# Second experts of a two-layer block: state kept with tokens on partitions

## The edit

The state of the second experts is held with tokens on partitions. The input is transposed once per half and normed with bn_stats and bn_aggr on VectorE; the gate, scale and shift of the modulation are spread into rows once, in the second attention. In each item, mean and variance come from bn_stats and bn_aggr, the normed state is transposed once, and the up product takes it as before. The router multiplies the normed state, and its logits are scaled back with the deviation and the mean. In the down product the activations are the stationary operand, so that the output has tokens on partitions. There the gate is one number per partition; the bias b2 is loaded as rows (1 MB) and added by VectorE, as are the experts. The output is written as (tokens, channels). The semaphores of the other norms are merged, with the same order of work.

```diff
+    def dve_stats(self, dve, turn, h, src):
+        dve.bn_stats(self.stats[:, h, :], src).then_inc(self.measured, 1)
+        dve.wait_ge(self.measured, 3 * turn + 1)
+        dve.bn_aggr(self.mv[:, h, :], self.stats[:, h, :]).then_inc(self.measured, 1)
+        dve.wait_ge(self.measured, 3 * turn + 2)
+        dve.tensor_scalar(self.plus_eps[:, h, :], self.mv[:, h, 1:2], EPS, None, ALU.add).then_inc(self.measured, 1)
...
+    def dve_apply(self, dve, turn, h, src, dst):
+        dve.wait_ge(self.rooted, turn + 1)
+        dve.tensor_scalar(dst, src, self.mv[:, h, 0:1], self.rstd[:, h, 0:1], ALU.subtract, ALU.mult)\
+           .then_inc(self.applied, 1)
...
+    def pe_turn(self, pe, i):
+        pe.wait_ge(self.norm.applied, self.item_turn(i) + 1)
...
+        pe.transpose(self.t_ps[i % HALVES], self.xn[:, i % HALVES, :], self.k.ident).then_inc(self.t_done, 1)
...
     def dve_first(self, dve, i):
-        self.norms[i % HALVES].dve_scale(dve, at_item(i), self.normed(i))
-        self.scale_x(dve, E1 * i).then_inc(self.xe_first, 1)
+        dve.wait_ge(self.t_done, i + 1)
+        self.scale_x(dve, E1 * i, self.t_ps[i % HALVES]).then_inc(self.xe_first, 1)
...
+        dve.tensor_copy(self.xt[:, i % HALVES, :], self.t_ps[i % HALVES]).then_inc(self.t_out, 1)
...
-            mm = pe.matmul(self.y_ps[g % 2][:, 0:P], self.w[:, i // HALVES, e, F1 + P * fc:F1 + P * fc + P],
-                           self.hid[:, g % self.HS, fc, :], start=(fc == 0), stop=(fc == FC1 - 1))
+            mm = pe.matmul(self.y_ps[g % 2][:, 0:P], self.hid[:, g % self.HS, fc, :],
+                           self.w[:, i // HALVES, e, F1 + P * fc:F1 + P * fc + P], start=(fc == 0), stop=(fc == FC1 - 1))
...
-    def pe_comb(self, pe, i):
-        pe.wait_ge(self.r.comb_ready, i + 1)
-        since(pe, self.comb_out, i)
-        for e in range(E1):
-            mm = widen(pe, self.k, self.comb_ps[i][:, P * e:P * e + P], self.r.comb[:, i % HALVES, e:e + 1])
-        mm.then_inc(self.comb_done, 1)
...
+    def dve_bias(self, dve, g):
...
+        so_far = self.state(i) if e == 0 else self.acc
+        dve.scalar_tensor_tensor(self.acc, self.b2[:, l, e, :], self.r.comb[:, h, e:e + 1], so_far, ALU.mult, ALU.add)\
+           .then_inc(self.biased, 1)
...
     def dve_weigh(self, dve, g):
...
+            dst = self.acc if e < E1 - 1 else self.state(i + HALVES)
+            dve.scalar_tensor_tensor(dst, y, comb, self.acc, ALU.mult, ALU.add).then_inc(self.tw_done, 1)
```

The order of GpSimd and of TensorE in an item:

```diff
+        for nxt in range(2, ITEMS):
+            e1.norm.pool_root(pool, e1.item_turn(nxt), nxt % HALVES)
+            e1.pool_later(pool, E1 * nxt + 1)
+            e1.r.exp(pool, nxt)
+            e1.pool_later(pool, E1 * nxt + 2)
+            e1.pool_later(pool, E1 * nxt + 3)
...
             e1.pe_up(pe, g)
-            if more and e == 1:
-                e1.pe_mean(pe, i + 1)
             if more and e == 2:
-                norms[(i + 1) % HALVES].pe_wide(pe, at_item(i + 1))
-
+                e1.pe_turn(pe, i + 1)
+            if more and e == 3:
+                e1.pe_logits(pe, i + 1)
             if g > E1:
                 e1.pe_down(pe, g - 1)
-            if e == 1:
-                e1.pe_comb(pe, i)
-            if more and e == 1:
-                norms[(i + 1) % HALVES].pe_var(pe, at_item(i + 1))
```

The order of VectorE in an item (lines of expert e handle g - 1 first):

```diff
             if e == 0:
...
                 e1.dve_weigh(dve, g - 1)
-                e1.dve_finish(dve, i - 1)
...
+                if more:
+                    e1.dve_stats(dve, nxt)
+                e1.r.weights(dve, i)
             if e == 1:
                 if more:
-                    e1.dve_center(dve, nxt)
-                    e1.r.find_best(dve, nxt)
-                    norms[nxt % HALVES].dve_eps(dve, at_item(nxt))
-                    e1.r.take_pair(dve, nxt)
+                    e1.dve_apply(dve, nxt)
                 e1.dve_weigh(dve, g - 1)
...
             if e == 3:
                 e1.dve_weigh(dve, g - 1)
                 if more:
-                    e1.r.weights(dve, nxt)
+                    e1.dve_logits(dve, nxt)
+                    e1.r.find_best(dve, nxt)
+                    e1.r.take_pair(dve, nxt)
+                    e1.r.mark_pair(dve, nxt)
```

More of the change, by code:

```diff
@@ L55 @@
 FC1 = F1 // P
-ROUTER = 3 * E1 + E1 * FC1
+ROUTER = 2 * E1 + E1 * FC1
 NPAR = ROUTER + 2 * E1
@@ L149, in __init__, with modulated @@
         self.plus_eps, self.rstd = k.sb(f"var_plus_eps{half}", [P, 1]), k.sb(f"rstd{half}", [P, 1])
-        (self.mean_done, self.centered, self.squared, self.var_done, self.eps_added, self.rooted, self.wide_done,
-         self.normed, self.modulated) = (k.sem(f"norm{half}_{n}") for n in (
-             "mean", "centered", "squared", "var", "eps", "rooted", "wide", "normed", "modulated"))
+        self.sums, self.steps, self.rooted = (k.sem(f"norm{half}_{n}") for n in ("sums", "steps", "rooted"))
+    def modulated(self, at):
+        return 5 * at + 5
     def bank(self, at):
@@ L189, in pe_wide @@
         pe.wait_ge(self.rooted, at + 1)
-        widen(pe, self.k, self.bank(at)[:, 2 * P:3 * P], self.rstd).then_inc(self.wide_done, 1)
+        widen(pe, self.k, self.bank(at)[:, 2 * P:3 * P], self.rstd).then_inc(self.sums, 1)
     def dve_scale(self, dve, at, dst):
-        dve.wait_ge(self.wide_done, at + 1)
-        dve.tensor_tensor(dst, dst, self.bank(at)[:, 2 * P:3 * P], ALU.mult).then_inc(self.normed, 1)
+        dve.wait_ge(self.sums, 3 * at + 3)
+        dve.tensor_tensor(dst, dst, self.bank(at)[:, 2 * P:3 * P], ALU.mult).then_inc(self.steps, 1)
     def dve_modulate(self, dve, at, dst, layer, slot):
-        dve.wait_ge(self.normed, at + 1)
+        dve.wait_ge(self.steps, 5 * at + 4)
         scale, shift = (self.k.mod[:, layer, n:n + 1] for n in (slot + 1, slot))
[L199 to L207, removed]
+        dve.tensor_scalar(dst, dst, scale, shift, ALU.mult, ALU.add).then_inc(self.steps, 1)
+AT_A0, AT_E0, AT_A1 = range(3)
 class Router:
@@ L1126, in dve_x, with __init__, pool_root @@
         dve.scalar_tensor_tensor(x, self.qo_ps[h][:, 0:P], self.k.mod[:, 1, 2:3], x, ALU.mult, ALU.add).then_inc(self.x_done, 1)
+class TokenNorm:
+    def __init__(self, k):
+        self.k = k
+        self.stats, self.mv = k.sb("token_stats", [P, HALVES, 6]), k.sb("token_mean_var", [P, HALVES, 2])
+        self.plus_eps, self.rstd = k.sb("token_plus_eps", [P, HALVES, 1]), k.sb("token_rstd", [P, HALVES, 1])
+        self.measured, self.rooted, self.applied = (k.sem(f"token_{n}") for n in ("measured", "rooted", "applied"))
+    def dve_stats(self, dve, turn, h, src):
[4 more added lines that the diff above has]
+        dve.tensor_scalar(self.plus_eps[:, h, :], self.mv[:, h, 1:2], EPS, None, ALU.add).then_inc(self.measured, 1)
+    def pool_root(self, pool, turn, h):
+        pool.wait_ge(self.measured, 3 * turn + 3)
+        pool.tensor_tensor(self.rstd[:, h, :], self.plus_eps[:, h, :], self.k.neg_half, ALU.pow).then_inc(self.rooted, 1)
+    def dve_apply(self, dve, turn, h, src, dst):
+        dve.wait_ge(self.rooted, turn + 1)
+        dve.tensor_scalar(dst, src, self.mv[:, h, 0:1], self.rstd[:, h, 0:1], ALU.subtract, ALU.mult)\
+           .then_inc(self.applied, 1)
@@ L1129, with __init__ @@
 class Experts1:
     UPS, XS, HS = 3, 4, 3
-    def __init__(self, k, norms):
-        self.k, self.norms = k, norms
+    def __init__(self, k):
+        self.k = k
         self.r = Router(k, "r1", E1, renormalised=True)
+        self.norm = TokenNorm(k)
         self.pars = k.sb("pars", [P, LY, NPAR])
         self.w = k.e1_flat.rearrange("p (l e n) -> p l e n", l=LY, e=E1)
+        self.b2 = k.e0_place.a[:, 0:LY * E1 * P].rearrange("p (l e n) -> p l e n", l=LY, e=E1)
         later = Place(k.score_place)
-        self.hs = [k.h, later.take([P, L])]
-        self.xn = later.take([P, L])
+        self.s = later.take([P, 2, HALVES, P])
+        self.x, self.rows, self.sums = later.take([P, HALVES, P]), later.take([P, 3, P]), later.take([P, LY * E1])
+        self.xn, self.xt, self.scaled = later.take([P, HALVES, P]), later.take([P, HALVES, P]), later.take([P, P])
@@ L1149, in __init__ @@
[L1149 to L1159, removed]
+        self.rows_ps, self.x_ps = b[4], (b[3][:, 0:P], b[4][:, P:2 * P])
+        self.t_ps, self.lg = (b[0][:, 0:P], b[3][:, P:2 * P]), (b[0][:, P:P + E1], b[3][:, 2 * P:2 * P + E1])
+        self.pars_loaded, self.b2_loaded, self.w_loaded = k.sem("pars_loaded"), k.sem("e1_b2_loaded"), [k.sem(f"e1_w_loaded{l}") for l in range(LY)]
+        (self.rows_wide, self.rows_out, self.x_turned, self.entered, self.t_done, self.t_out, self.xe_first, self.xe_later,
+         self.h_done, self.gelu_done, self.down_done, self.biased, self.tw_done, self.pre_step, self.x_done, self.stored) = (
+             k.sem(f"e1_{n}") for n in ("rows_wide", "rows_out", "x_turned", "entered", "t", "t_out", "xe_first", "xe_later",
+                                        "h", "gelu", "down", "biased", "tw", "pre", "x", "stored"))
@@ L1161, in par, with state @@
+    def state(self, i):
```

(159 more changed lines are left out.)

150 lines of the change are left out of this document (59 added, 91 removed).

## The computation

```python
x = x + ga * _L1_attn_ref(h, ...)
h = _layernorm(x, axis=-1) * (1 + cb) + sb
x = x + gb * _L1_ffn_ref(h, ...)

def _moe_layer(x, rw, rb, g, b, w1, b1, w2, b2):        # 4 layers, E=4, H=128, F=512
    logits = x @ rw + rb
    vals, idx = top_k(softmax(logits), 2); vals = vals / vals.sum()
    mu = x.mean(axis=-1, keepdims=True)
    xc = x - mu
    xhat = xc * rsqrt((xc * xc).mean(axis=-1, keepdims=True) + 1e-5)
    xe = xhat[None] * g[:, None, None, :] + b[:, None, None, :]
    h = gelu(einsum('ebsh,ehf->ebsf', xe, w1) + b1)
    y = einsum('ebsf,efh->ebsh', h, w2) + b2
    expert_out = x[None] + y
    return einsum('bse,ebsh->bsh', comb, expert_out)    # comb holds vals at idx
```

## Where the time went without the edit

| what | value |
|---|---|
| median time of 3 runs | 244.56 us (244.29 to 244.59) |
| profiled execution, its own time | 243.51 us |
| its span, slowest core | 241.0 us (cores 239.8 to 241.0) |
| busy share of the span, TensorE / VectorE / ScalarE / GpSimd | 93% / 62% / 49% / 35% |
| chain that ended last, share of TensorE | 75% |
| busy from 200 to 210 us: TensorE / VectorE / ScalarE / GpSimd | 10.00 / 5.07 / 6.04 / 5.63 us |
| granted clock from 200 to 210 us | 1.00 |

### Its profile

How to read it: one execution, slowest core, us unless ns; L and a number is a source line. 1 busy time by engine, 2 the same in 40 slices (tenths; PEclk the granted TensorE clock), 3 DMA queues, 4 the chain that set the end, 5 groups by cost and what they waited for, 6 DMA issues and landing times.

```text
span 241.0 us, 5509 instructions; the slowest of 8 cores (239.8 to 241.0 us)
## 1 busy us (share of the span) xinstructions
PE 224.7 (93%) x1944; PEld 195.9 (81%) x1944; DVE 148.3 (62%) x593; ACT 117.3 (49%) x325; POOL 83.4 (35%) x139
## 2 busy tenths in 40 slices
PE   7998988897989977999999999998989999999994
PEld 7877857564866667999899888887979999999994
DVE  2576685469746799468787766983454544534432
ACT  5623143368324752111226746865634665556572
POOL 4695521006303332003102230560075456447431
PEclk9799999999999999999999999999999999999999
DMA  6879999103400299991000000000000000000000
GB/s 159 218 180 200 222 300 352 72 1 111 168 0 4 76 307 299 313 362 42 4 0 0 4 0 4 0 0 3 0 1 3 0 4 0 3 1 3 0 12 11
DMA packets 8218, 20.72 MB, mean 86 GB/s; under 512 B 1696, under 2 KB 6048, under 8 KB 7552
## 3 DMA queue, kind: packets, MB, share of 16 engines
q1 hardware_dynamic: 7472, 19.46, 27.6%
q10 hardware_dynamic: 720, 0.92, 1.5%
HBM read 17.37 MB, written 0.13 MB: 73 GB/s over the span
## 4 chain that ended last, share of the span: by engine, by line
PE 75%; DVE 10%; issue 6%; POOL 4%; ACT 4%; POOLq 0%; DVEq 0%
PE bank L1206 11%; PE bank L1232 10%; PE bank L824 8%; PE bank L595 7%; PE bank L611 4%; PE bank L131 3%; PE bank L856 3%; PE bank L138 3%; PE bank L457 3%; PE bank L502 3%; PE bank L162 2%; PE bank L730 2%; PE bank L1102 2%; PE bank L567 2%; PE bank L1071 2%
## 5 line engine op out<-in xcount | busy, mean ns | idle before, releaser
L1216 ACT ACTIVATE scores<-bank,pars 128x128 f32<-128x128 f32 x128 | 36.5, 370 | 21.8 <-PE bank L1206 21.7
L1206 PE MATMUL bank<-scores,e_w 128*128 128x128 f32 x256 | 34.6, 278 | 0.0
L1232 PE MATMUL bank<-scores,e_w 128*128 128x128 f32 x256 | 33.9, 276 | 0.0
L1206 PEld LDWEIGHTS bank<-scores,e_w 128*128 128x128 f32 x256 | 31.1, 192 | 0.5 <-POOL scores L1186 0.2
L1232 PEld LDWEIGHTS bank<-scores,e_w 128*128 128x128 f32 x256 | 31.0, 192 | 0.0
L186 POOL TENSOR_TENSOR rstd<-var_plus_eps,neg_half 128x1 f32<-128x1 f32 x16 | 8.8, 551 | 60.1 <-DVE var_plus_eps L181 60.1
L824 PE MATMUL bank<-qk,e_w 128*128 128x128 f32 (+1 forms) x192 | 26.0, 278 | 0.0
L1255 DVE SCALAR_TENSOR_TENSOR scores<-bank,pars,scores 128x128 f32<-128x128 f32 x32 | 11.2, 350 | 21.4 <-PE bank L1232 17.5
L824 PEld LDWEIGHTS bank<-qk,e_w 128*128 128x128 f32 (+1 forms) x192 | 22.9, 182 | 0.7 <-issue 0.3
L595 PE MATMUL bank<-e_w,mlp_w 128*128 128x256 f32 (+4 forms) x88 | 20.7, 357 | 3.0 <-DVE e_w L582 1.6
L833 ACT ACTIVATE rope_parts<-bank 128x256 f32<-128x256 f32 (+1 forms) x24 | 9.1, 380 | 26.9 <-PE bank L824 22.2
(11 more groups left out here) (167 smaller groups left out, 462.9 us busy)
## 6 DMA issues: line engine op xcount, KB each, us to landing
e_w<-in_e_w SPq DMA_DIRECT2D x4, 2048.0 KB, 19.7
e_w<-in_e_w SPq DMA_DIRECT2D x4, 960.0 KB, 11.8
e_w<-kerple_shifted SPq DMA_DIRECT2D x2, 1024.0 KB, 11.8
a_w<-in_a_w SPq DMA_DIRECT2D x1, 1041.0 KB, 8.0
e_w<-in_w_qk SPq DMA_DIRECT2D x4, 256.0 KB, 6.7
e_w<-kerple_shifted SPq DMA_DIRECT2D x2, 256.0 KB, 3.9
w_v_o<-in_w_v SPq DMA_DIRECT2D x1, 512.0 KB, 15.0
w_v_o<-in_w_o SPq DMA_DIRECT2D x1, 512.0 KB, 4.7
```

Of the source, the lines that this page charges most:

```text
L1206: mm = pe.matmul(self.h_ps[g % self.UPS][:, P * fc:P * fc + P], self.w[:, i // HALVES, e, P * fc:P * fc + P], self.xe[:, g % self.XS, :], ...
L1216: op = act.activation(self.hid[:, g % self.HS, fc, :], self.h_ps[g % self.UPS][:, P * fc:P * fc + P], ACT.Gelu, bias=self.par(i // HALVES, ...
L1232: mm = pe.matmul(self.y_ps[g % 2][:, 0:P], self.w[:, i // HALVES, e, F1 + P * fc:F1 + P * fc + P], self.hid[:, g % self.HS, fc, :], start= ...
```

## A guess before measuring

TensorE was taken to set the last stage's pace. Gains of 4.2 (six items), 0.4 (last item), 0.5 and 1.3 us (first item) make 6.4, plus 0.4 for less waiting: 6.8 us, so 237.8 us, range 235.3 to 240.6.

## Measured

New time over old: 0.9911, so faster.

The changed kernel takes 242.67 us (median, 242.46 to 242.71) where the one before takes 244.44 us in the same comparison: 1.77 us less, a ratio of 0.9911 with a 95% interval of 0.9886 to 0.9936. The forecast was 237.8 us. Of the kernels in the experiments two (fill and late) had one run each disturbed by a slower state of the chip, and their other runs are given.

The account below looks back on a forecast made before the run.

Parts of the forecast that it names:

- TensorE sets the pace of the items: Last stage: an item takes 8.61 us; TensorE alone would then need 7.5 us, 1.1 us less.
- a late root: Each item: root queued on GpSimd behind a power and two scalings; next transpose about 0.4 us late, gain 0.7 us.
- the way named to a slower kernel: Items: VectorE, waiting in order, becomes the limit at 9 us; 2.7 us added in all, 247.3 us; slower 0.05.
- Six items at 0.7 us: Last stage: six items each gain 0.7 us, 4.2 us in all.
- 0.4 us for the last: End of the last stage: the last item loses its gate transposes, a gain of 0.4 us.
- 0.4 us for items that wait less: Last stage: 0.4 us more gain if some items wait less than counted.
- The first item starts 0.5 us sooner: Start of the item stretch, where the second half's norm chain still holds TensorE: first item about 0.5 us sooner.
- its stalls of 1.3 us: First item: stalls, as 0.63 us before L1172 and the slower start at 177.20, mostly go, gaining 1.3 us.
- The start of the first half, inside the attention, is even: Second experts' first half, started inside the attention: less TensorE work against more VectorE work, no gain or loss.

Follow-up runs that it names:

- fill: Changed kernel with seven dummy matmuls on TensorE just ahead of the transpose of the first half's normed state: 240.28, 240.39 and 241.31 us, ratio 0.9828.
- late: Kernel before the change, with GpSimd's root for item 0 behind the power of the router's exp instead of ahead: 245.52, 245.95 and 248.80 us, ratio 1.0124.

## Looking back

### Why the prediction was wrong

The main cause: inside the second attention, ahead of the second experts, the first half's new norm makes TensorE wait 1.66 us for VectorE, which waits 1.16 us for a root queued on GpSimd behind a normalising. The stretch around it, from the write of the experts' input x of half 0 to that of half 1, grew from 20.34 to 21.7 us on every core, and on six of eight cores TensorE's granted clock fell to half behind the wait, which cost them 0.7 to 2.8 us more. The slowest core of the traced execution gave back 3.9 us of the 5.2 us gained in the section behind, which holds the items. With the root alone moved ahead of the normalising the kernel took 239.93 us, with the wait filled by spare matmuls 240.39 us, against 242.67 us as changed and 244.44 us before. The forecast was 237.8 us.

- TensorE sets the pace of the items; what goes from its list comes back in time, less 0.4 us an item for a late root. Right: an item takes 7.90 us instead of 8.61, a gain of 0.71 us where 0.7 was forecast, and 0.47 us of each item are lost ahead of the transpose, by the late root, where 0.4 was forecast. VectorE, busy for 7.4 to 7.7 of 10 us between 180 and 220 us (core 2), which makes some 6.0 us an item where 6.7 was forecast, did not become the limit, the way named to a slower kernel.
- Six items at 0.7 us, 0.4 us for the last and 0.4 us for items that wait less: 5.0 us. From item 2's place in TensorE's list, inside item 1, to the end it was 4.63 us (58.45 - 52.04, less 1.78 us, two products of 0.89, because that place lies one expert later in the new list). About right; one item of the four timed from 192.98 to 224.92 us took 8.22 us and not 7.90, with a wait of 0.23 us of the up product for a scaling on GpSimd.
- The first item starts 0.5 us sooner and its stalls of 1.3 us go: 1.8 us. It gave 0.6 us, so this term was too large by 1.2 us. The two stalls that were named come to 1.0 us: a wait of 0.63 us, and two up products that took 2.35 us, some 0.4 more than two such products in a row elsewhere. Old waits went, but a new one of 1.47 us came, at the down product that needs the buffer of expert 0's weighting, which VectorE has behind the second half's norm. With the weighting moved ahead 0.7 us of it came back. The term was too large because it was taken from TensorE's old waits, and the new order of VectorE was not followed there.
- "The start of the first half, inside the attention, is even: less TensorE work, more VectorE work." This is the step that failed. The stretch took 1.36 us more on every core, and with the clock up to 4.2 us more. The step weighed sums of work, and these were in fact nearly even (with the root moved, the stretch took 20.44 us against 20.34 where the clock stayed full). The place of one wait was not weighed. GpSimd's order was read for the items and not here, and no term stood for TensorE's clock.

Summed for the slowest core of the changed kernel: 4.63 + 0.6 - 1.36 - 2.5 - 0.14 (the section ahead of the attention) = 1.23 us, where the medians differ by 1.77 us. The rest is less than what the start of a core differs by, from one execution to another: the unchanged kernel passed a point of the first block between 136.9 and 138.1 us on its cores in one execution, and between 137.1 and 141.4 us in another. With both the root and the weighting moved the kernel took 238.49 us, 4.2 us less than as changed. That this is near the 237.8 us of the forecast does not make the forecast right, which was for the change without these two edits.

What stays open is what the clock's fall hangs on. TensorE was idle for 2.4 of the 4 us that lie between 8 and 12 us after x of half 0 in the changed kernel, and the clock fell on 12 of 16 cores in two such traces. With the root moved, alone and together with the weighting, it was idle for 1.1 of them, in two waits (0.4 and 0.73 us), and 4 of 16 cores fell. With the wait filled, 0.7 us was left and none of 8 fell. But with a single wait of 1.38 us made in the old kernel, which left TensorE idle for 1.4 of 4 us, more than with the root moved, again none of 8 fell. In the changed kernel more idle time went with more falls, but neither the length of a wait nor that sum is shown to decide it, and these are few cores: if a core falls in one case of four, none of eight falls about one time in ten. That the fall goes when this wait is filled, and that it is what costs the further 0.7 to 2.8 us, is shown; that any wait of such a size brings it is not.

The Trainium skill, "TensorE: Matmul & The Clock Gate", in its Part 1 on the clock gate, has two states, half rate at 1.2 GHz and full rate at 2.4 GHz, set by how busy the array has lately been. The trace agrees with the two states: windows of 2 us at 0.50 and at 1.00, and 16 instructions of small matmuls at 1.92 instead of 1.07 us.

### What to carry to other kernels

When a chain is moved from one engine to another, follow its order through every engine that it touches, at its entry as well as in the steady loop: a root of 0.57 us queued behind a normalising of 1.08 us, which itself still waited for its input, cost 1.26 us (21.70 - 20.44), before the clock. Here a wait of TensorE was dearer than its length, as the clock fell behind it on most cores, and with eight cores the slowest sets the time, so look at the granted clock of every core and not of one. Compare cores with and without the fall in one trace: they part the cost of the wait (1.36 us) from that of the clock (2.50 us on the slowest core).

### What the runs showed of the hardware

- The granted clock fell to 0.50 behind waits of 0.40 and 0.73 us with matmuls between them, on 4 of 16 cores (two kernels with the root moved). By an estimate from the windows of 2 us (one at 0.75 counts as half of it at 0.50) it stayed there for about 3.4 us on these and for 3.4 to 6.8 us on the six cores of the changed kernel, though TensorE was busy for nearly all of the time after the waits. Cores of the changed kernel with the same instructions and the same first wait, 1.65 to 1.67 us, parted: the stretch took 21.70 us on one and 24.20 us on another.
- Cores that run the same program differ by up to 4.3 us at one point of the first block (137.1 to 141.4 us). On one core of the changed kernel 24 instructions of the first projection took 4.93 us, 0.21 us each, and on another 16 took 2.05 us, 0.13 us each; the first was 2.1 us later from 15 us on. The Trainium skill, "TensorE: Matmul & The Clock Gate", Part 1, says that the number of slow matmuls at the start differs from run to run; the traces agree.
- On VectorE, bn_stats of 128x128 float32 took 0.29 to 0.30 us, with the input in PSUM or not, and bn_aggr 0.18 us. GpSimd's power took 0.54 to 0.60 us for one column and 1.05 to 1.16 us for four.
